# Hyperbolic attention: a value product split among the scores, its copy and the normalisation moved

## What was changed

The first of a half-step's two value products (12 matmuls) is issued in three parts of four, behind the score pieces 2, 5 and 8 of the same half-step, where it stood behind all 12 pieces. VectorE copies its result ahead of the square, where it did so behind it. In half-steps with h = 1, but for the last, the normalisation stands behind the 12 clamps that it stood ahead of. In the first half-step alone, TensorE gets 24 extra transposes whose result is not used, and the first three bins of the second unit come behind score pieces 2, 3 and 4 in place of 5, 7 and 9.

```diff
--- before.py
+++ after.py
@@ -112,6 +112,8 @@
 
 EXPS = 6
 BIN_AFTER = (5, 7, 9)
+VALUES_AFTER = (2, 5, 8)
+FIRST_BIN_AFTER = (2, 3, 4)
 IDLE_AT = 3 * P
 EPS_LN = 1e-5
 ONE_EPS = float(np.float32(1.0 + 1e-7))
@@ -937,8 +939,10 @@
 
                 if not end:
                     clamps(g, 2 * h + 1)
+                    save(*prev2(g, h)[0])
                 square(*prev(g, h)[1])
-                save(*prev2(g, h)[0])
+                if end:
+                    save(*prev2(g, h)[0])
                 if end:
                     residual(0)
                     statistics(0)
@@ -949,10 +953,12 @@
                     add_roots(g, 2 * h + 1)
                 if last and not end:
                     copy_yT(0)
-                if h:
+                if h and last:
                     normalise(g - 1)
                 if not last:
                     clamps(*after(g, h)[0])
+                if h and not last:
+                    normalise(g - 1)
                 if not end:
                     square(g, 2 * h)
                 if end:
@@ -1114,20 +1120,22 @@
                         o += w
                 last.then_inc(t_ready, 1)
 
-            def values(g, u):
-
-                if u == 0:
-                    pe.wait_ge(v_ready, g + 1)
-                pe.wait_ge(p_ready, (unit(g, u) + 1) * NB)
-                if not (isinstance(g, int) and unit(g, u) == 0):
-                    pe.wait_ge(o_saved, unit(g, u))
-                for i, (c, jt) in enumerate(VALUES):
+            def values(g, u, lo=0, hi=len(VALUES)):
+
+                if lo == 0:
+                    if u == 0:
+                        pe.wait_ge(v_ready, g + 1)
+                    pe.wait_ge(p_ready, (unit(g, u) + 1) * NB)
+                    if not (isinstance(g, int) and unit(g, u) == 0):
+                        pe.wait_ge(o_saved, unit(g, u))
+                for i, (c, jt) in list(enumerate(VALUES))[lo:hi]:
                     k, o = PLACE[c, jt]
                     w, q = width(c, jt), 32 * (jt % 4)
                     v = Vg[:, jt, u, (1 - c) * VW:2 * VW]
                     last = mm(PS[q:q + (1 + c) * VW, O0, BANK - w:BANK], v, PT[:, u % 2, k, o:o + w],
                               start=(i < 4), stop=True, skip_group_check=True)
-                last.then_inc(pv_done, 1)
+                if hi == len(VALUES):
+                    last.then_inc(pv_done, 1)
 
             def summed(g, u):
 
@@ -1230,8 +1238,9 @@
                 if not first:
                     for i in range(NP):
                         scores(g, 2 * h + 1, i)
-                if not first:
-                    values(*prev2(g, h)[0])
+                        if i in VALUES_AFTER:
+                            lo = 4 * VALUES_AFTER.index(i)
+                            values(*prev2(g, h)[0], lo, lo + 4)
                 for k in range(NTB):
                     transposed(*prev(g, h)[0], k, first=first)
                 if not first:
@@ -1249,8 +1258,11 @@
                 for i in range(NP):
                     if not last:
                         scores(*after(g, h)[0], i)
-                    if i in BIN_AFTER:
-                        transposed(*prev(g, h)[1], BIN_AFTER.index(i))
+                    where = FIRST_BIN_AFTER if first else BIN_AFTER
+                    if first and i == where[0]:
+                        keep_warm(24, O0)
+                    if i in where:
+                        transposed(*prev(g, h)[1], where.index(i))
                 for k in range(len(BIN_AFTER), NB):
                     transposed(*prev(g, h)[1], k)
 
```

## The computation

```python
x = x + attn(layernorm(x))
x = x + ffn(layernorm(x))

# attn, per head, D = 8, T = 1024
tq, sq = expmap0_split(q)            # time and space parts on the hyperboloid
tk, sk = expmap0_split(k)
neg_inner = tq @ tk.T - sq @ sk.T    # T x T
dist = arccosh(maximum(neg_inner, 1.0 + 1e-07))
scores = where(causal, -dist ** 2 / sqrt(D), -inf)
attn = softmax(scores) * spike_mask
y = attn @ v                         # then @ W_out + b_out
```

## The kernel as it stood

| | |
|---|---|
| median of three runs | 703.46 us (699.1 to 703.98) |
| the profiled execution's own time | 698.98 us |
| span of its profile | 697.2 us |
| TensorE (PE) matmuls busy | 612.4 us, 88% |
| VectorE (DVE) busy | 602.0 us, 86% |
| ScalarE (ACT) busy | 581.5 us, 83% |
| GpSimd (POOL) busy | 109.9 us, 16% |
| mean granted clock of TensorE | 0.858 of the full one |
| chain of waits that ended last | PE 53%, DVE 19%, ACT 14%, issue 12% |

### One profiled run, no edit

One profiled execution on the slowest core, in us unless ns is written; L12 is line 12 of the kernel. 1 busy time (PEld: TensorE's weight loads), 2 busy tenths in 40 slices (PEclk: granted clock), 3 DMA queues, 4 the chain that ended last, 5 costly groups with the idle time before them and its releaser, 6 DMA issues.

```text
span 697.2 us, 11361 instructions
## 1 busy us (share of the span) xinstructions
PE 612.4 (88%) x3773; PEld 364.7 (52%) x3773; DVE 602.0 (86%) x1276; ACT 581.5 (83%) x504; POOL 109.9 (16%) x101
## 2 busy tenths in 40 slices
PE   3757677898989899989999998999998999899997
PEld 2432344464545455555546564646463646477574
DVE  5889999989989998999898989898989898995252
ACT  2456997898999997999799979997999899996441
POOL 5008011122111121112111202030202020211000
PEclk9995567787889897898889888988898889899999
DMA  4016324030303030303030303030303020200011
GB/s 125 0 23 132 88 61 122 22 71 16 77 15 76 16 76 16 75 15 75 15 75 15 75 15 75 15 75 8 81 12 77 2 47 14 61 1 2 0 31 31
DMA packets 15869, 31.91 MB, mean 46 GB/s; under 512 B 2656, under 2 KB 8160, under 8 KB 13792
## 3 DMA queue, kind: packets, MB, share of 16 engines
q0 software_dynamic: 2304, 16.78, 12.1%
q1 hardware_dynamic: 12496, 14.18, 7.4%
q10 hardware_dynamic: 1040, 0.58, 0.4%
HBM read 9.50 MB, written 4.19 MB: 20 GB/s over the span
## 4 chain that ended last, share of the span: by engine, by line
PE 53%; DVE 19%; ACT 14%; issue 12%; DMA 1%; DVEq 1%; SPq 0%; ACTq 0%
PE PS L1099 15%; PE PS L1082 10%; PE PS L1128 8%; DVE Z L800 6%; PE PS L1112 5%; DVE Z L820 5%; ACT X L547 5%; ACT Z L548 3%; PE PS L1085 3%; PE PS L1139 3%; ACT L583 2%; DVE Z L806 2%; PE PS L1178 2%; PE PS L1189 2%; PE PS L1108 2%
## 5 line engine op out<-in xcount | busy, mean ns | idle before, releaser
L800 DVE TENSOR_SCALAR_CACHE_REDUCE Z<-PS 128x512 f32<-128x512 f32 (+3 forms) x384 | 200.0, 554 | 31.7 <-PE PS L1085 18.9
L557 ACT ACTIVATE PT<-PS 128x512 f32<-128x512 f32 x288 | 163.8, 602 | 42.4 <-PE PS L1112 33.5
L1099 PE MATMUL PS<-ident,Z 128*128 128x128 f32 x1152 | 187.0, 287 | 8.9 <-ACT PT L557 8.0
L1082 PE MATMUL PS<-Ks,Qs 64*128 64x512 bf16 (+3 forms) x384 | 145.3, 410 | 35.2 <-DVE Z L800 28.1
L1099 PEld LDWEIGHTS PS<-ident,Z 128*128 128x128 f32 x1152 | 143.2, 148 | 54.5 <-issue 23.9
L820 DVE TENSOR_TENSOR Z<-Z 128x4108 f32<-128x4108 f32 x32 | 143.2, 4475 | 0.8 <-ACT Z L533 0.8
L816 DVE TENSOR_TENSOR Z<-Z,X 128x2060 f32<-128x2060 f32 (+1 forms) x32 | 125.6, 3927 | 0.1
L388 POOL TENSOR_TENSOR Dg<-nident,Z 128x1024 bf16<-128x1024 f32 x32 | 62.7, 1960 | 386.0 <-DVE Z L820 374.5
L547 ACT ACTIVATE X<-Z 128x4108 f32<-128x4108 f32 (+1 forms) x32 | 114.1, 3567 | 4.8 <-DVE Z L810 4.6
L533 ACT ACTIVATE Z<-Z 128x4108 f32<-128x4108 f32 x32 | 116.3, 3636 | 0.9 <-DMA Z<-X 0.8
L1128 PE MATMUL PS<-PT,Vg 128*18 128x512 f32 (+7 forms) x768 | 111.8, 616 | 4.3 <-DVE yS L827 2.8
(11 more groups left out here) (189 smaller groups left out, 485.9 us busy)
## 6 DMA issues: line engine op xcount, KB each, us to landing
Z<-X POOLq DMA_DIRECT2D x16, 1024.0 KB, 8.2
Qs<-qk_parts SPq DMA_DIRECT2D x56, 48.0 KB
Ks<-qk_parts SPq DMA_DIRECT2D x56, 48.0 KB
qk_parts<-Z SPq DMA_DIRECT2D x6, 256.0 KB, 3.9
qk_parts<-PT SPq DMA_DIRECT2D x6, 256.0 KB, 4.3
xres<-in_L_attn_x SPq DMA_DIRECT2D x4, 256.0 KB, 6.5
out<-X SPq DMA_DIRECT2D x4, 256.0 KB, 2.3
Qs<-qk_parts SPq DMA_DIRECT2D x28, 32.0 KB
```

Of the source, the lines that this page charges most:

```text
L557: nc.scalar.activation(PT[:, u % 2, k, :], PS[:, T0 + k % NTB, :], ACT.Exp, scale=-SIGMA).then_inc(p_ready, 1)
L800: nc.vector.tensor_scalar(Z[:, u, own:own + w], PS[:, Z0 + i % NZB, 0:w], ONE_EPS, None, ALU.max, ALU.min, accum_out=Z[:, u, col:col + 1]) ...
L1082: last = mm(PS[:, bank, 0:w + x], Qs[e:e + ROWS, pr, t * P:(t + 1) * P], Ks[e:e + ROWS, pr, c * BANK:c * BANK + w + x], start=True, stop=True)
L1099: mm(PS[:, bank, o:o + P], Z[:, u, column(t, jt):column(t, jt) + P], ident[:], is_transpose=True, start=(o == 0), stop=True, skip_group_ch ...
```

## Measured

New time over old: 1.0297, so slower.

The kernel with the change takes 721.07 us (median of five, 719.97 to 725.98) where the kernel before took 703.46 us (median of five): a ratio of 1.0297, 95% interval 1.0252 to 1.0342. It is slower by about 18 us. The profile of after has a span of 718.2 us, 21.0 us more than before.

What follows compares the result with a forecast made beforehand. The prediction took the repeated half-step, with ScalarE and VectorE both nearly full, to set the end. From 703.5 us it took 13 for the normalisation and 2 for the first half-step, added 6.5 for the clock: 695 us, range 680 to 713.

Steps and rivals of the forecast that it cites:

- The idle stretch: Before the bins at 435.28: up to 5 us idle, then a lower clock, three bins about 0.6 us more each, 1.8 us.
- The charge for it, "0.5 us on average": Bins ahead of the logarithm, slower after an idle stretch: 0.5 us charged on average in 13 half-steps, 6.5 us added.
- the prediction's own rival: TensorE idles before bins every half-step: 1.8 us 13 times, 23 us or more, 712 us; slower by over 1%: chance 0.30.
- The value product "among the scores fills gaps of TensorE": Split value product among the scores: fills TensorE's gaps where ScalarE is the limit, freeing only an idle stretch before bins.
- The normalisation behind the clamps: Half-step closing a group: clamps start about 1.1 us earlier, saving 2.2 of 3.2 us of waits, 13 us in six.
- The first half-step: First half-step, where ScalarE is busy only 1.64 of 4.00 us: gets its bins earlier, saving perhaps 2 us.

## Looking back

### Why the prediction was wrong

The prediction was 695 us, in a range of 680 to 713 us, with faster as the likeliest. The measured time is 721.07 us. The main cause of the slowdown is where TensorE's lower clock falls. (A half-step is one pass of the kernel's repeated work on its units; every second one, with h = 1, also normalises a group.) The first value product now runs among the scores and its copy is early, so nothing is left for TensorE ahead of the first bins that wait for exponentials (the fourth to the sixth of a unit; the first bins, for short): it stands idle 4.57 us (0.81 us before), the granted clock is down to 0.53 when they start, four transposes take 1.12 us in place of 0.66 us, and ScalarE, which has no time to spare, waits up to three times (0.65, 0.68, 0.42 us). In twelve half-steps of the profile these waits come to 21.8 us, where there were none before, and the twelve grew by 21.2 us.

ScalarE's other waits changed places and kept their sum. Those for bins of the second unit fell from 19.1 to 2.0 us, and those for clamps rose from 2.0 to 19.2 us. Of the latter 12.5 us lie in three half-steps with h = 1, in which the clock falls once more among the scores and the value parts hold up the clamps: these take 40.1 to 40.6 us, not 36.2 to 37.5. Half-steps with h = 0 that took 34.14 us take 35.8 to 37.0 us.

- **The idle stretch.** The prediction named it, gave it "up to 5 us" and priced its effect at three bins of 0.6 us. Both held (4.57 us; 0.65, 0.68 and 0.42 us of waits, 1.3 to 2.0 us in a half-step).
- **The charge for it, "0.5 us on average", 6.5 us in 13 half-steps.** This is the step that failed. The prediction gave no reason for charging less than a third of its own 1.8 us, and the fall came in every half-step: 21.8 us of waits in twelve. The full price, 23 us, stood in the prediction's own rival, at 712 us. That was still short of 721 us, because it kept the 15 us of savings of two other terms, of which hardly any came.
- **The value product "among the scores fills gaps of TensorE", so that its place there was charged nothing.** That fits the half-steps at the full clock only. At the lower one a part takes 1.89 us, clamps wait 0.78 and 1.54 us for scores, and the second pair of roots 4.30 us. The three half-steps with h = 1 that had this took 3.5 us more each than the three without, 10.4 us in all. In the kernel before, a fall over the whole product behind the scores was free (half-steps with h = 0 took 34.14 us with it).
- **The normalisation behind the clamps, 13 us in six half-steps.** This term failed too. It was to save 2.2 of 3.2 us of waits in each half-step with h = 1. With no fall in a costly place such a half-step takes 35.6 us, 1.9 us less, since the normalisation now stands ahead of the square and ScalarE waits 1.4 us for clamps behind it; that would be 11 us in six. But it was not to be had. With the normalisation alone moved the kernel took 710.96 against 703.44 us: two of its six half-steps with h = 1 took 35.6 us, and the clock's falls now met bins of half-steps with h = 0, one of which took 38.32 us in place of 34.14 us. In the whole change the waits it aimed at went, and as large ones for clamps came in their place.
- **The first half-step, 2 us.** It was 43.5 us before and 42.7 us after: 0.8 us.
- **Not the rival causes.** GpSimd's diagonal takes 3.81 us where it took 1.89 us, and its copy of the values 4.65 us where it took 0.91 us. The diagonal now starts 0.24 us behind one of VectorE's adds, where it started 0.36 us ahead of it, and the copy runs beside the other add, where it had ended before that add began. VectorE's two adds came out at 2.30 and 5.53 us in place of 3.69 and 4.42 us, 0.3 us less in sum. The whole change with its idle stretch filled took 35.61 us in a half-step with h = 1 at the full clock, with these in it; the kernel with the normalisation alone moved, in which GpSimd's instructions are short, took 35.59 us in one. And with the split alone, where GpSimd is as quick as before, the kernel was still 9 us slower.

By parts on one chip: before 703.44 us, split alone 712.38 us, split with the early copy 720.12 us; the whole change was 721.07 us against 703.46 us. The early copy costs 7.7 us; what it does in the trace is to move an idle stretch of about the same length from ahead of the second value product to ahead of the bins. Ahead of the product it isn't free either: the bins behind it come later, and ScalarE waits 18.0 us for them in twelve half-steps, against 22.5 us with the copy early. The rest of the 7.7 us lies in waits for the second unit's bins and for clamps, and in the first half-step.

The Trainium skill, "TensorE: Matmul & The Clock Gate", section "HAM oscillation — how this bites in real kernels", describes a loop whose every pass has a wait that takes the clock down, so that the work behind it starts slowly each time. The trace agrees: 3.4 to 4.7 us idle, then a clock of about half (4.57 us, then 0.53), in every one of twelve half-steps. The Trainium skill, the same page, section "Part 4: PE-mode transpose", has transposes not counting as busy time in the way that matmuls do. The kernel with 32 unused transposes in the stretch bears this out only in part. The clock was full (1.00) at the bins behind them; it fell later, at 458 us, with TensorE busy 0.96 or more of each microsecond for 7 us ahead of it, among transposes and matmuls both. No run tells the two apart.

What stays open is what sets the place of the falls once the stretch is filled. With 32 transposes in it the four executions took 703.2 to 729.0 us, the faster the higher their mean clock (0.922 to 0.876), and the median was that of the unfilled kernel. In the slowest of them, the one with a trace, the waits for the first bins fell from 21.8 to 4.1 us in twelve half-steps, and those for the second unit's bins rose from 2.0 to 20.0 us, since the clock now fell there. That the idle stretch and its low clock make the 21.8 us, and that the price of a fall depends on its place, is shown; what moves the falls to later work, with TensorE busy, is not.

### What to carry to other kernels

Read the granted clock by stages, not as a mean: before and after it went from 0.858 to 0.888 while the kernel became 3% slower. Where TensorE has time to spare and its neighbours have none, its free time is best left where a lower clock hurts nobody (here a whole product behind the scores); work that is taken out of such a place leaves a gap in front of something else. Before moving work of an engine that isn't the limit, write down what stands behind the new gap, and charge the lower clock there in full in every pass.

### What the runs showed of the hardware that was not expected

- A fall of the clock came in different places in half-steps of the same instructions, and returned with a period of several half-steps: after the change every second one with h = 1 took 40.1 to 40.6 us, the others 36.9 to 37.1 us. With a small change of order in every second half-step (the normalisation) the falls came in others too.
- In the kernel with the filled stretch the clock fell at 458 us, where TensorE had been busy 0.96 or more of each microsecond since 451 us, so a gap right ahead isn't needed. (The last gap, of 1.00 us, ended at 450.6 us.)
- One extra small bf16 matmul ahead of each score piece left nine of thirteen half-steps at 1.00 in the changed kernel with the filled stretch (mean 0.93 to 0.95), and brought the kernel before from 0.85 to 0.86 down to 0.82 to 0.84.
- GpSimd and VectorE slowed each other, and in these pairs the one that started second took longer than otherwise. GpSimd's diagonal started 0.36 us ahead of an add of VectorE (128x2060): 1.89 and 3.69 us. It started 0.24 us behind the add: 3.81 and 2.30 us. A GpSimd copy of 128x288 float32 that started 1.19 us behind an add of 128x4108 took 4.65 us, where it took 0.91 us in the kernel before, and ended 0.3 us behind the add; that add, which started while the diagonal ran, took 5.53 us in place of 4.42 us.
